# Graph attention with residual and layer norm: the destinations' attention scores in four column groups of TensorE instead of two

## The edit

The scores take four column groups of 32 instead of two: group m + 2q holds heads 6q to 6q+5 of block m. Each group sums only the three 128-row chunks in which its heads lie, so the count of these matmuls stays at twelve a pair; the closing matmuls against the identity go from two to four. The head dimension then spans 102 partitions instead of 44, `apart` is loaded in four pieces of 6 rows instead of two of 12, and the turned weights are copied out by two VectorE instructions in place of one.

```diff
-M2 = 32 + H
+M2 = 96 + H // 2
...
-                        nc.vector.tensor_copy(u_dst[half_rows, c, h:h + 1], ups[half_rows, H + h:H + h + 1]
+                        at = 2 * (c % 3) + i
+                        nc.vector.tensor_copy(u_dst[half_rows, c, at:at + 1], ups[half_rows, H + h:H + h + 1]
...
                             for e in b.blks:
-                                sp.dma_start(apart[32 * e.m:32 * e.m + H, b.k, 1:P + 1],
-                                             apart_rows[e.pick(), :].to_broadcast([H, P])).then_inc(apart_in[b.k], 16)
+                                for g in (e.m, e.m + 2):
+                                    sp.dma_start(apart[32 * g:32 * g + H // 2, b.k, 1:P + 1],
+                                                 apart_rows[e.pick(), :].to_broadcast([H // 2, P])
+                                                 ).then_inc(apart_in[b.k], 16)
...
                         if not b.level:
-                            for c in range(C):
-                                for e in b.blks:
-                                    nc.tensor.matmul(score_ps[32 * e.m:32 * e.m + 32, :], u_dst[:, c, :],
-                                                     xdT[:, e.s, c * P:(c + 1) * P], start=(c == 0), stop=False)
-                        for e in b.blks:
-                            last = nc.tensor.matmul(score_ps[32 * e.m:32 * e.m + H, :], edge_terms[:, e.s, 0:H], ident[:],
-                                                    start=bool(b.level), stop=True)
+                            for k in range(C // 2):
+                                for q in range(2):
+                                    for e in b.blks:
+                                        g, c = e.m + 2 * q, q * (C // 2) + k
+                                        nc.tensor.matmul(score_ps[32 * g:32 * g + 32, :], u_dst[:, c, :],
+                                                         xdT[:, e.s, c * P:(c + 1) * P],
+                                                         start=(k == 0), stop=False)
+                        for q in range(2):
+                            for e in b.blks:
+                                g = e.m + 2 * q
+                                last = nc.tensor.matmul(
+                                    score_ps[32 * g:32 * g + H // 2, :],
+                                    edge_terms[:, e.s, q * (H // 2):(q + 1) * (H // 2)],
+                                    ident[:], start=bool(b.level), stop=True)
...
+                        def turned_heads(t):
+                            return wm_ps[:, t, :, 0:b.w, 0:H // 2].rearrange("p q m h -> p m q h")
+
+                        def heads(t):
+                            return wmd[:, b.k, t, 0:b.w, :].rearrange("p m (q h) -> p m q h", q=2)
+                        nc.vector.tensor_copy(heads(1), turned_heads(1))
                         if not b.level:
-                            nc.vector.tensor_copy(wmd[:, b.k, 0:2, :, :], wm_ps[:, :, :, 0:H]).then_inc(wm_set, 1)
+                            last = nc.vector.tensor_copy(heads(0), turned_heads(0))
```

More of the change, by code:

```diff
@@ L411, in gnn_program @@
             score_ps = psum[:, 6 * 512:6 * 512 + P]
-            wm_ps = psum[:, 7 * 512:7 * 512 + 128].rearrange("p (t m h) -> p t m h", t=2, m=2)
-            den_ps = psum[:, 7 * 512 + 128:7 * 512 + 128 + 2 * H].rearrange("p (m h) -> p m h", m=2)
+            wm_ps = psum[:, 7 * 512:7 * 512 + 256].rearrange("p (t q m h) -> p t q m h", t=2, q=2, m=2)
+            den_ps = psum[:, 7 * 512 + 256:7 * 512 + 256 + 2 * H].rearrange("p (m h) -> p m h", m=2)
             def sems(names):
@@ L643, in step @@
                             hold(pe, below_set, soon.p + 1)
-                            nc.tensor.transpose(wm_ps[:, 0, :, :].rearrange("p m h -> p (m h)")[:, 0:M2],
+                            nc.tensor.transpose(wm_ps[:, 0, :, :, :].rearrange("p q m h -> p (q m h)")[:, 0:M2],
                                                 weightT[:, soon.i, :], ident[0:M2, 0:M2])
-                            nc.tensor.transpose(wm_ps[:, 1, :, :].rearrange("p m h -> p (m h)")[:, 0:M2],
+                            nc.tensor.transpose(wm_ps[:, 1, :, :, :].rearrange("p q m h -> p (q m h)")[:, 0:M2],
                                                 top[:, soon.i, :], ident[0:M2, 0:M2]).then_inc(wm_done, 1)
@@ L754, in soft_top @@
                         dve.wait_ge(score_set, b.p + 1)
-                        dve.wait_ge(apart_in[b.k], 32 * b.lap + 16 * b.w)
+                        dve.wait_ge(apart_in[b.k], 64 * b.lap + 32 * b.w)
                         wait(dve, top_set, b.p - 1)
@@ L772, in take_weights @@
                         wait(dve, alpha_set, b.p - 3)
+                        def turned_heads(t):
[3 more added lines that the diff above has]
+                        nc.vector.tensor_copy(heads(1), turned_heads(1))
                         if not b.level:
-                            nc.vector.tensor_copy(wmd[:, b.k, 0:2, :, :], wm_ps[:, :, :, 0:H]).then_inc(wm_set, 1)
+                            last = nc.vector.tensor_copy(heads(0), turned_heads(0))
                         else:
-                            nc.vector.tensor_copy(wmd[:, b.k, 1, :, :], wm_ps[:, 1, :, 0:H])
-                            nc.vector.tensor_tensor(wmd[:, b.k, 0, 0:b.w, :], wm_ps[:, 0, 0:b.w, 0:H],
-                                                    edge_terms[:, b.slots, H:2 * H], ALU.mult).then_inc(wm_set, 1)
+                            last = nc.vector.tensor_tensor(
+                                heads(0), turned_heads(0),
+                                edge_terms[:, b.slots, H:2 * H].rearrange("p m (q h) -> p m q h", q=2), ALU.mult)
+                        last.then_inc(wm_set, 1)
                     def match(b):
```

## What the kernel has to compute

```python
ft = einsum('nhd,ed->nhe', hh, W_fc)          # 50000 nodes, 12 heads of 64
a1, a2 = (ft * attn_l).sum(-1), (ft * attn_r).sum(-1)
e = leaky_relu(a1[src] + a2[dst], 0.2)        # 25000 edges, sorted by dst
ee = exp(e - segment_max(e, dst)[dst])
alpha = ee / segment_sum(ee, dst)[dst]
agg = segment_sum(alpha[:, :, None] * ft[src], dst)
out = layernorm(x + relu(einsum('nhd,ed->nhe', hh, W_res) + agg))
```

## Where the time went without the edit

| what | value |
|---|---|
| time, median of 3 | 2094.22 us (2093.27 to 2094.64) |
| profiled execution | 2094.15 us, span 2092.3 us |
| TensorE busy | 2016.0 us, 96% |
| VectorE busy | 1514.7 us, 72% |
| GpSimd busy | 1343.7 us, 64% |
| ScalarE busy | 1206.0 us, 58% |
| second stage | from about 830 us to the end |
| score matmuls L621 | 2352 records, first at 830.3, last at 2006.0 us |

### Profiler output for the unedited kernel

The page is one execution under the profiler, slowest core; times in us unless marked ns, Lnnn a source line. Parts: engine busy times, 40 slices in busy tenths (PEclk is TensorE's granted clock), DMA queues, the critical chain, the costliest instruction groups (busy, mean ns, idle before and its releaser), DMA issues.

```text
span 2092.3 us, 61648 instructions
## 1 busy us (share of the span) xinstructions
PE 2016.0 (96%) x18894; PEld 1955.7 (93%) x18894; DVE 1514.7 (72%) x4919; ACT 1206.0 (58%) x2087; POOL 1343.7 (64%) x1696
## 2 busy tenths in 40 slices
PE   6999999999999995999999999999999999999994
PEld 6999999999999995999999999999999999999984
DVE  5888888888888885566667666766766766766763
ACT  4888888888888884344444444444444444444442
POOL 2444444444444445678888878888888887888852
PEclk9999999999999997999999999999999999999997
DMA  6999999999999997555566666666666666666631
GB/s 236 375 396 398 395 395 398 393 398 396 396 399 394 397 397 252 135 154 162 169 171 184 184 175 192 193 185 194 199 188 195 203 191 192 204 198 193 206 119 43
DMA packets 172736, 535.81 MB, mean 256 GB/s; under 512 B 57851, under 2 KB 86173, under 8 KB 172692
## 3 DMA queue, kind: packets, MB, share of 16 engines
q1 hardware_dynamic: 118420, 325.42, 43.2%
q0 software_dynamic: 54272, 209.83, 31.7%
HBM read 326.57 MB, written 235.18 MB: 268 GB/s over the span
## 4 chain that ended last, share of the span: by engine, by line
PE 56%; issue 2%; POOL 1%; DVE 1%; ACT 1%; DMA 0%; POOLq 0%; DVEq 0%; ACTq 0%
PE psum L577 13%; PE psum L608 13%; PE psum L602 13%; PE psum L621 7%; PE psum L587 6%; PE psum L654 2%; PE psum L624 1%; PE psum L644 1%; POOL xs L527 0%; ACT xdT L678 0%; DMA xd<-in_x_dram,idx 0%; POOL out_dram L563 0%; PE psum L646 0%; DVE res L718 0%; POOL rstd L556 0%
## 5 line engine op out<-in xcount | busy, mean ns | idle before, releaser
L236 PE MATMUL psum<-w_node,xT 128*128 128x130 f32 x4704 | 592.6, 275 | 2.4 <-DVE res L294 2.2
L236 PEld LDWEIGHTS psum<-w_node,xT 128*128 128x128 f32 x4704 | 558.6, 191 | 2.9 <-issue 2.4
L673 ACT COPY aggT<-psum 128x768 f32<-128x768 f32 x201 | 160.7, 800 | 596.1 <-PE psum L577 587.2
L355 POOL TENSOR_SCALAR negmean<-part 128x1 f32<-128x1 f32 x392 | 203.7, 520 | 402.7 <-DVE res L294 401.5
L264 ACT ACTIVATE junk<-res,negmean 128x768 f32<-128x768 f32 x392 | 367.3, 937 | 115.7 <-POOL negmean L355 115.7
L294 DVE SCALAR_TENSOR_TENSOR res<-psum,xin 128x384 f32<-128x384 f32 x784 | 402.1, 550 | 0.0
L808 DVE TENSOR_SCALAR res<-res,negmean,rstd 128x768 f32<-128x768 f32 x201 | 128.1, 679 | 289.1 <-POOL rstd L556 289.1
L247 PE MATMUL psum<-ident,xin 128*128 128x128 f32 x2352 | 321.8, 273 | 11.0 <-DMA xin<-in_x_dram 11.0
L577 PE MATMUL psum<-same,y 128*128 128x128 f32 x2412 | 315.8, 281 | 3.1 <-DVE y L738 3.1
L608 PE MATMUL psum<-w_agg,aggT 128*128 128x128 f32 x2412 | 312.1, 279 | 0.0
L272 ACT COPY xT<-psum 128x768 f32<-128x768 f32 x392 | 305.6, 780 | 7.8 <-PE psum L247 7.8
(11 more groups left out here) (84 smaller groups left out, 2352.2 us busy)
## 6 DMA issues: line engine op xcount, KB each, us to landing
xin<-in_x_dram SPq DMA_DIRECT2D x196, 768.0 KB, 7.3
out_dram<-res SPq DMA_DIRECT2D x195, 768.0 KB, 5.1
dst_row<-in_dst_rows_dram SPq DMA_DIRECT2D x100, 128.0 KB
apart<-apart_rows SPq DMA_DIRECT2D x201, 6.0 KB
xd<-in_x_dram,idx POOLq DMA_INDIRECT x201, 4.8
out_dram<-res,out_idx POOLq DMA_INDIRECT x201, 4.1
passed_terms<-wmd SPq DMA_DIRECT2D x200, 0.2 KB
edge_terms<-source_terms,idx POOLq DMA_INDIRECT x196, 3.1
```

The lines of the kernel that those rows point to most:

```text
L236: last = nc.tensor.matmul(ps[:, c // 3, c % 3, :], xT[:, t % 2, c * P:(c + 1) * P], w_node[:, c, :], start=True, stop=True)
L355: nc.gpsimd.tensor_scalar(negmean[:, s, j, :], part[:, s, j, 0:1], part[:, s, j, 1:2], -1.0 / F, ALU.add, ALU.mult).then_inc(mean_ready, 1)
```

## On the chip

About level: a run takes 0.31% less time than it did.

The kernel after takes 2088.05 us (median of 8, 2085.96 to 2088.43) against 2093.64 us for the kernel before on the same chip: ratio 0.9969, interval 0.996 to 0.9978, so about 6 us less.

A forecast was written before the change was run, and what follows sets the result against it. The prediction took GpSimd's period in the edge stage as the bound, so most of TensorE's 49 us would not arrive. GpSimd's 0.06 us a pair, 6 us in all, gave 2088 us, between 2070 and 2097 us.

The forecast's parts named there:

- Four column groups halve the 1.33 us of the scores: Edge stage, TensorE's 24 score records a pair: four groups side by side instead of two, 0.67 us less per pair.
- The closing matmuls cost little: Edge stage, last score matmuls on TensorE: they become eight records in four groups, costing nothing or little.
- the wider transposes an estimated 0.1 to 0.15 us: Edge stage, TensorE's two transposes of the weights: growing from 44 to 102 columns costs 0.1 to 0.15 us.
- TensorE's own saving of 0.5 us a pair and 49 us: Edge stage: TensorE by itself gains some 0.5 us per pair, 49 us over 98 pairs; most not expected to arrive.
- GpSimd has no slack: Edge stage: eight indirect DMAs and 0.3 us issue gaps fill GpSimd's 12.16 us between rstds, with no wait for TensorE.
- 0.23 us of slack: First projection: TensorE starts 0.23 us after the evacuation ends; once 0.5 us faster, it waits there for GpSimd.
- the step: The prediction's reasoning that GpSimd is full in the edge stage and TensorE, with 0.23 us of slack, will wait for it.
- the way to 2104 us: Second weight copy and two more loads lengthen GpSimd's period 0.1 us a pair, 10 us in all; slower had chance 0.12.
- 0 to 0.15 us a pair from DMAs that overlap VectorE less: GpSimd's period in the edge stage shrinks as stretched DMAs overlap VectorE less: 0 to 15 us, taken as 6 us.
- all of GpSimd's stretches vanished: Edge stage: no indirect DMA lasts beyond its usual 1.0 us, about 0.4 us a pair less, time near 2055 us.

## Looking back

### Why the prediction was right, and where it was mis-sized

The prediction was 2088 us and the measured time is 2088.05 us. The main cause of the small gain: in the edge stage GpSimd issues indirect DMAs and computes rstd without a pause, TensorE hangs on it by way of VectorE's normalisation and evacuation, and so the pair lasts as long as GpSimd's period although TensorE needs less. GpSimd's period went from 12.137 to 12.080 us a pair, and 98 pairs make 5.6 us.

- *Four column groups halve the 1.33 us of the scores.* Right: 0.68 us for the same 24 records.
- *The closing matmuls cost little, the wider transposes an estimated 0.1 to 0.15 us.* Half right. The closing matmuls take 0.33 us, against 0.32. The transposes cost nothing that shows: from the first of them to the next sums it is 1402.04 to 1402.22, 0.18 us, against 1406.34 to 1406.59, 0.25 us, before. What does cost TensorE time is a term that its sum left out: the denominators, which read the weights that are now copied in two steps, take 0.61 us instead of 0.51. In all, TensorE's own saving of 0.5 us a pair and 49 us was set too low: with rstd taken off GpSimd in both kernels (a multiplication on VectorE in its place, directly ahead of the normalisation), they took 2086.82 and 2024.88 us, 61.9 us apart, or 0.63 us a pair. This did not touch the predicted time, since little of it was expected to arrive.
- *GpSimd has no slack, and TensorE, with 0.23 us of slack, will wait for it at the first projection.* Right. After the change GpSimd's work and issue gaps fill a window of 1064 us from end to end, and TensorE waits in every pair for the evacuation that follows the normalisation, 34.0 us in 91 pairs, 0.37 us each. The slack was rather smaller: where TensorE waits, it starts 0.07 us after the evacuation ends, so 0.16 of the 0.23 us were free. Three experiments show that GpSimd is the cause. With half of the score matmuls simply left out of the kernel before, and nothing else of the change, the time was 2089.83 instead of 2093.95 us, and TensorE waited at the same place in 90 pairs. With rstd off GpSimd the change was worth 61.9 us instead of 6. With rstd computed twice the kernel after took 2177.4 instead of 2088.05 us. The last two change GpSimd's load and the moment of rstd together; no run parts them. What the step did not see is that GpSimd held the kernel a little already before the change: with rstd off GpSimd and nothing of the change, it took 2086.82 instead of 2093.74 us, 0.07 us a pair, and a pair of TensorE lasted 12.04 us in its timeline, under GpSimd's 12.137.
- *The change's additions collide with GpSimd (the way to 2104 us).* Didn't happen: GpSimd's period got shorter. Cutting only the matmuls gave 4 us, the whole change 6 us, and their intervals overlap, so the second copy and the extra loads show no price in the time. The 0.10 us that TensorE loses at the denominators is hidden by its wait for GpSimd.
- *0 to 0.15 us a pair from DMAs that overlap VectorE less, taken as 0.06.* The size came out at 0.057, but that it was met so closely is luck: 0.06 was chosen within its range, and no sum led to it. The trace puts it on the gathers of the sources, whose mean fell from 1.059 to 1.023 us, two a pair; those of the destinations rose from 1.227 to 1.238 us. That VectorE's position is the reason was argued, and no run isolates it.
- *If all of GpSimd's stretches vanished, about 0.4 us a pair, the time would be near 2055 us.* The 0.4 us is too little. In the kernel before, the means of the gathers of destinations (1.227 us), the scatters (1.221), the gathers of sources (1.059) and of the source terms (1.009) stand above the usual 1.00 us by 1.03 us a pair in all, two of each. GpSimd's period would then be some 11.1 us, an estimate from these means, and TensorE's, 11.41 us in its timeline with rstd off GpSimd, would be the limit.

The sum came out because GpSimd's period was read beside TensorE's; from TensorE's saving alone it would have been about 2045 us or less. That it met 2088.05 us to the tenth is the luck of the 0.06 us.

### What to carry to other kernels

An engine that is 64% busy over the whole program can be full in one stage: GpSimd was 80% busy in the edge stage, and the gaps ahead of its DMAs were the rest. Add these gaps to the busy time, and look for a wait that another engine has on it. If two engines have the same period, a saving on one arrives only when the other is relieved too: here 0.06 of 0.63 us a pair arrived, and that because GpSimd's own period got shorter. And a short instruction placed ahead of what a bound engine waits for can cost more than its length. The VectorE multiplication that stood in for rstd takes 0.17 us; ahead of the copy of the weights, for which TensorE's denominators wait, it cost 28 us in the kernel before and 33 us in the kernel after, against its place directly ahead of the normalisation.

### What the runs showed of the hardware

The loads of 32 columns take 109 ns each in the kernel after, and 24 of them with their matmuls start within 0.68 us, 28 ns apart, against 55 ns with two column groups before. So the loads and matmuls of different column groups overlap, and going from two groups to four halved the price of a record again.

GpSimd's indirect DMA has no fixed length. The usual one took 1.00 us, but with rstd off GpSimd in the kernel after (the multiplication directly ahead of the normalisation), the first gather of the sources took 1.73 us, while VectorE multiplied y and normalised; the rows are from GpSimd and then VectorE of that run:

```profile
1408.05 1.00 POOL L530 DMA_INDIRECT edge_terms<-source_terms,idx  x1 [0.30 <-issue]
1409.35 1.73 POOL L530 DMA_INDIRECT xs<-in_x_dram,idx  x1 [0.30 <-issue]
```

```profile
1409.21 0.96 DVE L746 TENSOR_TENSOR y<-xs,alpha 128x768 f32<-128x768 f32 x1
...
1410.28 1.27 DVE L826 TENSOR_SCALAR res<-res,negmean,rstd 128x768 f32<-128x768 f32 x2
```

The Trainium skill, "GPSIMD Engine Reference", section "1. Specifications", says that GpSimd shares its SBUF interfaces with VectorE, with contention against VectorE instructions of two SBUF inputs or in a performance mode of two ports. The rows agree as far as they go: the product y has two inputs in SBUF, and the DMA of 1.73 us lies beside it and beside the normalisation. No run here moved the VectorE instructions alone, so the cause stays argued. What the runs do show is that the long DMAs change places. In that run the gathers of the sources took 1.35 us in the mean, against 1.02 us in the kernel after, and the scatters 1.01 us, against 1.22:

```profile
L530 POOL DMA_INDIRECT xs<-in_x_dram,idx x182 | 245.5, 1349 | 55.5 <-issue 55.5
...
L564 POOL DMA_INDIRECT out_dram<-res,out_idx x192 | 194.7, 1014 | 72.3 <-issue 51.0 <-DVE res L826 14.4 <-DVE res L726 7.0
```
